# A new repeating order on all engines of a two-layer local-attention kernel, with limits and powers on GpSimd

### What is the reference?

```python
x = x + attention(layernorm(x))          # all 1024 positions, one head of 128
for l in range(2):
    q, k, v = split(shift_token(x) @ wqkv[l], 3)          # 128 -> 3 * 512, 8 heads of 64
    q = q / max(norm(q), 1e-12) * q_scale[l]
    k = k / max(norm(k), 1e-12) * k_scale[l]
    q, k = rotary_xpos(q, k)
    sim = mask(8 * q @ k.T)              # own block of 64 and the one before
    x = x + (softmax(sim) @ v) @ wo[l]
    h = shift_token(x)
    h = (h - mean(h)) / sqrt(var(h) + 1e-5) * ln_g[l] + ln_b[l]
    a, g = split(h @ w1[l] + b1[l], 2)   # 128 -> 2 * 341
    x = x + (a * gelu(g)) @ w2[l] + b2[l]
```

### What does the change do?

- Every engine gets a new order of the repeating round, and new lags. On TensorE the round was w2, q, k, qT, oT, v, up2, pT0, up0, kT, wo, up1, pT1, hnT, sc, hT, pv0, pv1. It is now kT, wo, up2, hnT, pT1, hT, sc, pv0, pv1, w2, qT, k, q, oT, v, up1, pT0, up0. The lags of up0 and up1 differ by one from that of up2, so up2 comes in other rounds than the two.
- The PSUM banks of the steps are dealt out anew, and with them what each step waits for.
- The two limits (the floor under the sums of squares, and the epsilon on the variance) move from VectorE (run_nfl, run_ep) into run_nw on GpSimd, just before the power.
- The last two tiles' seed and Newton steps on VectorE go; GpSimd's power serves them too.
- On GpSimd, km of a tile now comes at the head of the next round instead of at the end of its own.
- Filling and drain are written anew on all engines, and the repeating part of VectorE, ScalarE and GpSimd begins and ends one round later.

The matmuls and their shapes stay as they are. The core of the diff:

```diff
--- before.py
+++ after.py
-AT = dict(w2=10, q=1, k=1, qT=2, oT=4, v=1, up2=8, pT0=3, up0=8, kT=2, wo=4, up1=8, pT1=3, hnT=6, sc=2, hT=0, pv0=3,
-          pv1=3, hnTh=6, vc=1, hTh=0, ex0=2, ex1=2, oTc=3, sqq=0, sqk=0, gl0=7, gl2=7, kTc=1, pTc0=2, gl1=7, pTc1=2,
-          mx0=2, hTl=0, rc0=3, nb0=2, mx1=2, rc1=3, on0=3, nb1=2, on1=3, xo=9, pq=0, pk=0, qTc=1, bn=4, n2=0, u0=7,
-          ag=4, u2=7, x2=3, nfl=0, ep=4, u1=7, hnTl=5, hn=5, qa=0, ka=0, nw=0, km=0, fx=4, Dh=0, Dvb=3,
-          Dh2=5, Dout=12)
-PE_ORDER = ("w2", "q", "k", "qT", "oT", "v", "up2", "pT0", "up0", "kT", "wo", "up1", "pT1", "hnT", "sc", "hT", "pv0",
-            "pv1")
-BANK = dict(w2=3, q=1, k=2, qT=0, oT=4, v=3, up2=5, pT0=6, up0=1, kT=7, wo=4, up1=2, pT1=0, hnT=1, sc=(5, 7), hT=0,
-            pv0=6, pv1=4, S=0, T=4, AV=6, sh=0)
+AT = dict(kT=2, wo=4, up2=8, hnT=6, pT1=3, hT=0, sc=2, pv0=3, pv1=3, w2=9, qT=1, k=0, q=0, oT=3, v=0, up1=7, pT0=2,
+          up0=7, hnTh=6, pTc1=3, hTh=0, vc=1, ex0=2, ex1=2, oTc=3, sqk=0, gl1=7, gl0=7, sqq=0, kTc=1, pTc0=2, gl2=7,
+          mx0=2, hTl=0, nb0=2, rc0=3, rc1=3, mx1=2, on0=3, nb1=2, on1=3, xo=9, pk=0, pq=0, bn=4, qTc=1, u1=7, u0=7,
+          ag=4, x2=3, n2=0, u2=7, hnTl=5, km=1, hn=5, ka=0, qa=0, nw=0, fx=4, Dh=0, Dvb=3, Dh2=5, Dout=12)
+PE_ORDER = ("kT", "wo", "up2", "hnT", "pT1", "hT", "sc", "pv0", "pv1", "w2", "qT", "k", "q", "oT", "v", "up1", "pT0",
+            "up0")
+BANK = dict(kT=7, wo=4, up2=6, hnT=3, pT1=0, hT=2, sc=(4, 7), pv0=1, pv1=3, w2=5, qT=6, k=0, q=2, oT=4, v=5, up1=3,
+            pT0=1, up0=0, S=0, T=4, AV=6, sh=0)
...
-FIRST = dict(pe=10, act=9, dve=9, gp=9, sp=11)
-LAST = dict(pe=30, act=29, dve=29, gp=29, sp=31)
+FIRST = dict(pe=10, act=10, dve=10, gp=10, sp=12)
+LAST = dict(pe=30, act=30, dve=30, gp=30, sp=32)
...
-
             def run_nw(g):
                 s = g % R
                 cols = slice(0 if g < G else 2 * H, 2 * H + 1 if g >= R else 2 * H)
-                need(gp, d_nfl, min(g + 1, G))
-                need(gp, d_ep, g - R + 1)
+                if g >= R:
+                    need(gp, d_ag, g - R + 1)
+                    gp.tensor_scalar(mm[:, s, 2 * H:2 * H + 1], mv2[:, s, 1:2], EPS, 1.0, ALU.add, ALU.mult).then_inc(g_lim, 1)
+                if g < G:
+                    need(gp, d_n2, g + 1)
+                    gp.tensor_scalar(n2[:, s, :], n2[:, s, :], NORM_FLOOR2, 1.0, ALU.max, ALU.mult).then_inc(g_lim, 1)
+                need(gp, g_lim, min(g + 1, G) + max(g - R + 1, 0))
                 need(gp, a_ex0, min(g - R + 1, G))
                 need(gp, a_ex1, min(g - R + 1, G))
                 inverse_root(gp, yy[:, s, cols], mm[:, s, cols], s_newtn, g)
-
-            def run_km(g):
-                s = g % R
-                need(gp, g_ka, g + 1)
-                need(gp, s_newtn, g + 1)
...
-            def run_nfl(g):
-                s = g % R
-                need(dve, d_n2, g + 1)
-                dve.tensor_scalar(n2[:, s, :], n2[:, s, :], NORM_FLOOR2, 1.0, ALU.max, ALU.mult).then_inc(d_nfl, 1)
-
-            def run_ep(g):
-                s = g % R
-                need(dve, d_ag, g + 1)
-                need(dve, s_newtn, g + 1)
-                dve.tensor_scalar(mm[:, s, 2 * H:2 * H + 1], mv2[:, s, 1:2], EPS, 1.0, ALU.add, ALU.mult).then_inc(d_ep, 1)
-
-            def run_sd2(g):
-                s = g % R
-                need(dve, d_ep, g + 1)
-                seed(yy[:, s, 2 * H:2 * H + 1], mm[:, s, 2 * H:2 * H + 1]).then_inc(d_sd2, 1)
...
-            def run_nwd(g):
-                s = g % R
-                y, m = yy[:, s, 2 * H:2 * H + 1], mm[:, s, 2 * H:2 * H + 1]
-                need(dve, d_sd2, g - G + 3)
-                newton_dve(y, m, newt_d[:, :], s_newtd, 9 * (g - G + 2))
...
                 s = g % R
-                need(dve, s_newtd, 9 * (g - G + 3))
+                need(dve, s_newtn, g + R + 1)
                 need(dve, p_hnT, g - 1)
...
```

More of the change, by code:

```diff
@@ L551, in run_hn, with run_ka @@
                                  ALU.add, ALU.mult).then_inc(g_hn, 1)
+            def run_ka(g):
+                s = g % R
+                need(gp, d_pk, g + 1)
+                gp.tensor_tensor(qk[:, s % 2, 1, :], qk[:, s % 2, 1, :], t2[:, 1, :], ALU.add).then_inc(g_ka, 1)
             def run_qa(g):
@@ L811, in run_hnTh, with run_pTc1, run_hTh @@
                 act.activation(hnTh[:, s, :], ps[:, bank("hnT", g), 0:P], ACT.Copy).then_inc(a_hnTh, 1)
+            def run_pTc1(g):
+                need(act, s_xtab, 2 * DEPTH)
+                need(act, p_pT1, g + 1)
+                need(act, p_pv1, g)
+                act.activation(prT[:, 1, :, :], ps[:, bank("pT1", g), :].rearrange("p (c n) -> p c n", c=HP), ACT.Copy).then_inc(a_pTc1, 1)
+            def run_hTh(g):
+                s = g % R
+                need(act, p_hT, g + 1)
+                for product in (p_k, p_q, p_v):
+                    need(act, product, g - R + 1)
+                act.activation(hTh[:, s, :], ps[:, bank("hT", g), 0:P], ACT.Copy).then_inc(a_hTh, 1)
             def run_vc(g):
@@ L930, in step @@
                     run_oTc(g)
+                g, live = at(j, "sqk")
+                if live:
+                    run_sqk(g)
+                g, live = at(j, "gl1")
+                if live and g % 2 == 0:
+                    run_gl1(g)
+                g, live = at(j, "gl0")
+                if live and g % 2 == 0:
+                    run_gl0(g)
                 g, live = at(j, "sqq")
@@ L1008, in _ @@
-            run_pTc1(2)
+            run_vc(4)
+            run_sqk(4)
+            run_hTh(5)
+            run_sqq(4)
+            run_Tc(12)
+            run_oTc(1)
+            run_pTc1(2)
+            run_kTc(3)
+            run_pTc0(2)
+            run_ex(13)
+            run_vc(5)
             run_ex0(3)
+            run_sqq(5)
             run_ex1(3)
             run_sqk(5)
+            run_oTc(2)
+            run_ex(14)
+            run_kTc(4)
+            run_pTc1(3)
+            run_Tc(13)
@@ L1570, in _ @@
-            run_x1(9)
-            run_qTc(0)
-            run_n2(1)
+            run_n2(0)
+            run_pk(1)
+            run_hTl(2)
+            run_pq(1)
+            run_mx(10)
+            run_n2(1)
+            run_x1(8)
+            run_qTc(0)
+            run_mx(11)
+            run_mx0(0)
+            run_nb0(0)
+            run_mx1(0)
+            run_mv(7)
+            run_nb1(0)
+            run_hTl(3)
+            run_qTc(1)
+            run_pk(2)
+            run_pq(2)
+            run_x1(9)
@@ L1573, in _ @@
+            run_n2(2)
+            run_pk(3)
+            run_mx1(1)
+            run_mx0(1)
+            run_nb1(1)
+            run_nb0(1)
+            run_qTc(2)
+            run_rc0(0)
+            run_on0(0)
+            run_pq(3)
+            run_x1(10)
+            run_rc1(0)
+            run_on1(0)
+            run_n2(3)
             run_mv(8)
-            run_nfl(1)
             run_mx(12)
-            run_mx0(0)
-            run_mx1(0)
-            run_nb0(0)
-            run_nb1(0)
-            run_pq(2)
@@ L1600, in _ @@
+            run_nb0(2)
+            run_rc0(1)
+            run_mx1(2)
+            run_x2(0)
+            run_on1(1)
+            run_nb1(2)
+            run_pk(4)
+            run_on0(1)
+            run_pq(4)
+            run_hTl(5)
+            run_qTc(3)
+            run_n2(4)
+            run_bn(0)
+            run_mx(13)
+            run_x1(11)
+            run_mv(9)
+            run_x2(1)
             run_mv(10)
+            run_ag(0)
             run_mv(11)
-            run_mx(13)
-            run_n2(3)
@@ L1695, in _ @@
-            run_mx0(6)
-            run_rc1(5)
-            run_nb0(6)
-            run_mx1(6)
+            run_mx(15)
+            run_x1(13)
+            run_ag(2)
+            run_n2(6)
+            run_mx0(5)
+            run_nb0(5)
+            run_mx1(5)
+            run_rc0(4)
+            run_rc1(4)
+            run_on1(4)
+            run_on0(4)
+            run_nb1(5)
+            run_x2(3)
+            run_pk(7)
+            run_pq(7)
+            run_hnTl(1)
+            run_qTc(6)
@@ L1699, in _ @@
+            run_mv(12)
+            run_x1(14)
+            run_n2(7)
+            run_bn(3)
+            run_hnTl(2)
+            run_x2(4)
+            run_ag(3)
+            run_mx1(6)
+            run_rc1(5)
+            run_mv(13)
+            run_nb1(6)
             run_on1(5)
             run_rc0(5)
-            run_nb1(6)
+            run_mv(14)
+            run_mx0(6)
+            run_nb0(6)
+            run_on0(5)
+            run_hTl(8)
+            run_x1(15)
+            run_mv(15)
@@ L1737, in _ @@
-            run_u1(22)
+            run_u2(0)
+            run_mx0(7)
+            run_nb0(7)
+            run_mx1(7)
+            run_hnTl(3)
+            run_nb1(7)
+            run_rc0(6)
+            run_u1(0)
+            run_qTc(8)
+            run_rc1(6)
+            run_bn(5)
+            run_on0(6)
+            run_on1(6)
+            run_pk(9)
```

(304 more changed lines are left out.)

1598 lines of the change are left out of this document (590 added, 1008 removed).

### What does the profiler show before the change?

The page is one execution under the profiler, slowest core; times in us unless marked ns, Lnnn a source line. Parts: engine busy times, 40 slices in busy tenths (PEclk is TensorE's granted clock), DMA queues, the critical chain, the costliest instruction groups (busy, mean ns, idle before and its releaser), DMA issues.

```text
span 415.7 us, 12264 instructions
## 1 busy us (share of the span) xinstructions
PE 402.8 (97%) x4489; PEld 354.0 (85%) x4489; DVE 345.6 (83%) x946; ACT 325.7 (78%) x693; POOL 284.9 (69%) x268
## 2 busy tenths in 40 slices
PE   3999999999999989999999999999999999999986
PEld 3688888898898979898989888988989898989876
DVE  5785658989888889889898989898898889899675
ACT  2286546579777698988999998989898988988842
POOL 2249883977657878777777777687877778779210
PEclk9989999999999999999999999999999999999999
DMA  8800000210211021211112111221111122221101
GB/s 273 346 3 0 2 17 4 50 43 12 48 34 36 11 63 39 49 43 40 42 42 44 41 41 44 58 46 40 41 41 41 40 50 49 57 65 26 35 13 39
DMA packets 29843, 20.86 MB, mean 50 GB/s; under 512 B 20326, under 2 KB 24550, under 8 KB 29528
## 3 DMA queue, kind: packets, MB, share of 16 engines
q1 hardware_dynamic: 29496, 19.69, 18.8%
q10 hardware_dynamic: 288, 0.39, 0.3%
HBM read 6.43 MB, written 1.05 MB: 18 GB/s over the span
## 4 chain that ended last, share of the span: by engine, by line
PE 94%; DVE 3%; DMA 1%; ACT 1%; issue 1%; POOL 0%; DVEq 0%; POOLq 0%
PE ps L325 10%; PE ps L327 10%; PE ps L326 10%; PE ps L1976 8%; PE ps L2060 7%; PE ps L1965 7%; PE ps L1910 7%; PE ps L1994 6%; PE ps L1903 4%; PE ps L2052 3%; PE ps L2072 3%; PE ps L2022 3%; PE ps L2015 3%; PE ps L2040 3%; PE ps L1959 3%; PE ps L1868 2%
## 5 line engine op out<-in xcount | busy, mean ns | idle before, releaser
L343 POOL TENSOR_TENSOR yy<-mm,minus_half 128x17 f32<-128x17 f32 (+2 forms) x34 | 98.7, 2902 | 48.6 <-DVE mm L1424 36.5
L802 ACT ACTIVATE arena<-ps,arena,yy 128x128 f32<-128x128 f32 x256 | 93.6, 467 | 18.2 <-DVE arena L1285 18.0
L556 POOL TENSOR_TENSOR arena<-arena 128x512 f32<-128x512 f32 x32 | 41.1, 1286 | 20.2 <-DVE arena L1270 20.2
L1280 DVE TENSOR_REDUCE arena<-ps 128x4 f32<-128x512 f32 x64 | 43.9, 687 | 10.2 <-PE ps L1965 10.2
L1267 DVE TENSOR_TENSOR arena<-ps,xtab 128x512 f32<-128x512 f32 x64 | 43.7, 682 | 2.8 <-PE ps L327 2.5
L561 POOL TENSOR_TENSOR arena<-arena 128x512 f32<-128x512 f32 x32 | 41.0, 1282 | 6.1 <-DVE arena L1270 6.0
L325 PE MATMUL ps<-wqkv_h,qh 128*128 128x512 f32 x96 | 43.6, 454 | 0.0
L1270 DVE TENSOR_TENSOR arena<-ps,xtab 128x512 f32<-128x512 f32 x64 | 43.4, 679 | 0.0
L1392 DVE TENSOR_REDUCE mm<-arena 128x16 f32<-128x1024 f32 x32 | 38.6, 1205 | 0.8 <-ACT arena L866 0.6
L1976 PEld LDWEIGHTS ps<-arena 128*64 128x64 f32 x1024 | 33.1, 137 | 6.6 <-issue 3.0
L1976 PE MATMUL ps<-arena 128*64 128x65 f32 x1024 | 38.4, 225 | 0.2 <-ACT arena L910 0.2
(11 more groups left out here) (146 smaller groups left out, 1104.9 us busy)
## 6 DMA issues: line engine op xcount, KB each, us to landing
arena<-arena SPq DMA_DIRECT2D x64, 130.0 KB, 2.3
arena<-in_wqkv SPq DMA_DIRECT2D x1, 1536.0 KB, 12.1
arena<-in_xpos SPq DMA_DIRECT2D x1, 1024.0 KB, 9.2
arena<-xs SPq DMA_DIRECT2D x32, 32.0 KB
out<-x_in SPq DMA_DIRECT2D x16, 64.0 KB, 1.9
arena<-xs SPq DMA_DIRECT2D x32, 31.8 KB
arena<-x2s SPq DMA_DIRECT2D x30, 32.0 KB
arena<-x2s SPq DMA_DIRECT2D x30, 31.8 KB
```

What stands on the lines that cost most here:

```text
L343: gp.tensor_tensor(y, x, minus_half[:, 0:x.shape[1]], ALU.pow).then_inc(done, 1)
L802: last = act.activation(pr[:, s % 2, b, c, :], ps[:, bank("sc", g)[b], c * P:(c + 1) * P], ACT.Exp, bias=nb[:, s, b * HP + c:b * HP + c + ...
L1280: return dve.tensor_reduce(out=mx[:, s, b * HP:(b + 1) * HP], in_=ps[:, bank("sc", g)[b], :].rearrange("p (c n) -> p c n", c=HP), axis=AX. ...
```

### How fast was the old version?

| | us |
|---|---|
| median of three runs | 417.64 |
| the profiled execution's own time | 417.51 |
| its span in the profile | 415.7 |
| TensorE busy (97% of the span) | 402.8 |
| TensorE weight loads (85%) | 354.0 |
| VectorE busy (83%) | 345.6 |
| ScalarE busy (78%) | 325.7 |
| GpSimd busy (69%) | 284.9 |

### What did the forecast say?

The prediction took TensorE to bound the kernel: 417.64 us less 3.8 us for the cheaper place of hT and 0.9 us at the end gave 412.9 us, range 410.0 to 417.0.

### Did it help?

Faster: a run takes 1.1% less time than it did.

The new kernel takes 413.48 us (median of four runs, 413.25 to 413.77) against 417.82 us before: ratio 0.9894, 95% interval 0.9881 to 0.9908, so 4.3 us less. The forecast was 412.9 us.

A forecast was written before the change was run, and what follows sets the result against it.

The forecast's parts named there:

- TensorE bounds the kernel, and only cheaper matmuls or fewer gaps at the ends can help: Repeating part: TensorE busy for all of each 40 us stretch, so only faster matmuls or fewer end gaps shorten it.
- hT pays a change of form on both sides, 0.15 us a tile: TensorE: hT's single transpose between scores and value products takes 0.26 us; placed behind pT1, about 0.15 us a tile goes.
- 3.8 us from this for 32 tiles: Saving from moving hT: 4.8 us at most over 32 tiles, counted as 3.8 since direct passage may keep part.
- 0.9 us from the end, partly covered by other work: Kernel's end: without VectorE's last Newton chain about 1.2 us less, partly covered by TensorE's other work, so 0.9 us.
- The way to the other side, waits for ScalarE's copies: TensorE waits 0.3 us in each of 32 tiles for copies or scaled keys: adds 9.6 us, 422.5 us; slower 0.16.

### Why was the prediction right, and which of its terms weren't?

The measured outcome is 4.3 us less (417.82 to 413.48 us). The main cause is that TensorE does the same matmuls in less time: its busy time fell from 402.8 to 397.8 us, while its idle time rose by 1.1 us. The largest part is shown in the 20 repeating rounds. TensorE no longer goes there from the 64-row tiles of the scores to a full transpose and on to the value products: hT and hnT (two single transposes) together fell from 0.46 to 0.31 us, the round from 9.74 to 9.62 us, 2.4 us in all. With hT alone put back between scores and products the round was 9.83 us and the kernel took 416.3 us. The drain gained 3.2 us: 1.7 us because its matmuls followed each other more closely, 1.5 us because TensorE was idle for 1.2 instead of 2.7 us before its last matmul. In the new drain the powers of the last two tiles run on GpSimd beside VectorE; with Newton steps alone put back on VectorE the kernel took 417.0 us. The filling lost 1.7 us in the profiled runs, where the new kernel met its stretch of low clock at 60 us and the old one at 20 us.

Point by point:

- *TensorE bounds the kernel, and only cheaper matmuls or fewer gaps at the ends can help.* Right. With the two small operations a tile (floor and epsilon) put back on VectorE, the time was 413.7 us against 413.5, the round equal to 0.001 us.
- *hT pays a change of form on both sides, 0.15 us a tile.* Right, also in the old kernel: with hT moved ahead of the scores there, hnT and hT took 0.31 us in every round without a wait. The details differ: hT didn't fall to 0.11 us but to 0.20, as it now makes the passage to the scores that hnT made before; hnT fell to 0.11. With w2 (six long matmuls) as the detour instead of hT, w2 and the qT behind the products grew by 0.15 us together, so it isn't hT's shortness. Both sides show: 0.09 to 0.11 us on the group ahead of the partial tiles, 0.05 to 0.06 us on the first one behind them. The Trainium skill, "TensorEngine Tiling (Array Packing)", Key Properties, says that a change of the tiling mode drains TensorE. These runs agree in part, with 0.15 us as the price of the detour; the direct passage from 64 by 64 to 128 by 64 tiles showed none, as scores (0.97 us) and products (1.08 us) kept their times in both orders.
- *3.8 us from this for 32 tiles.* Too high for what the rounds gave, 2.4 us: there are 20 rounds, not 32, and 0.02 us of each came back in the q, k and v passes, for a reason not found. Filling and drain have an order of their own. In the new drain the matmuls took 1.7 us less as well, which the forecast didn't look at; how much of that is the same kind of passage was not taken apart.
- *0.9 us from the end, partly covered by other work.* The end was mis-sized: the drain gained 3.2 us. I counted one Newton chain (1.9 us against 0.8 us with the limit). In the new drain, with both chains put back right ahead of their users, the second starts only behind the first, TensorE waits 3.3 us for the two tiles, and the time rises by 3.5 us, part of it (about 1.1 us in the profiled run) by a low clock behind the wait. That is the price in the new drain, not the gain over the old one: there the two chains lay apart, from 399.17 and from 404.48 us, and right behind the second TensorE waited for only 0.2 us, then 0.8 us for the copies that the last up products read. By these waits the chain cost the old drain about 1 us at most (an estimate: 0.2 + 0.8), which would fit the 0.9 us. The rest of the 3.2 us came with the new order of the drain, which I had not counted and which needs the powers early, as the 3.5 us show. No run put the old drain's order back alone.
- *Nothing was counted for the filling.* It lost 1.7 us. The first hT now stands where its input is still on the way, and TensorE is idle for 2.28 us, with a granted clock of 0.72 and 0.85 between 60 and 68 us. But the wait alone doesn't make the loss. Two other profiled runs had the same filling and the same wait, with the low clock between 20 and 28 us, where the old kernel had it; they came to the rounds 2 us earlier, about 0.3 us ahead of the old kernel. So by these profiles the loss is the place of the low clock, and with the low clock early the new kernel would take about 2 us less than it did (an estimate from the two pairs of starts). With one block of scores put ahead of the first hT the kernel took 412.3 us, which isn't clearly less.
- *The way to the other side, waits for ScalarE's copies.* It didn't come in the new order, whose TensorE has no wait between 166 and 358 us. It came in three tries in which one operation alone was moved: hT ahead of the scores in the old kernel brought 418.8 us, or 451.4 us with a worse bank, and w2 between scores and products in the new one 432.1 us (421.4 us with another bank, where TensorE waited for VectorE instead). hT put back between scores and products in the new kernel brought no wait. That the new lags, banks and orders of the other engines serve to make room for the cheaper order is argued from these tries; no run took them apart.

The way was forecast rightly, but that the total was so close (412.9 forecast, 413.5 measured) is partly luck: a term too high by 1.4 us and a loss of 1.7 us that was left out met a gain at the end that was 2.3 us larger than counted.

### What carries over to other kernels?

Where TensorE never waits, read the distances between starts of groups: a group that takes longer than the same shape elsewhere can mark a passage between tile forms, and putting groups of partial tiles together saves it, if the PSUM banks allow the move without a wait. Read filling, rounds and drain apart, after allowing for the work that new lags shift between them, and split each into TensorE's busy and idle time before naming a cause. In a drain, count how many serial chains one engine runs one after the other: here two chains of 1.9 us right ahead of their users made TensorE wait 3.3 us.

### What was unexpected?

- A stretch of about 3.5 us with TensorE at half its clock (1.2 of 2.4 GHz: a 128x512 pass started every 0.43 us instead of 0.23) came once in most profiled runs, from 20 to 28 us in some and from 60 to 68 us in others, even for programs that are alike up to there. Two profiled runs with equal programs up to the first repeating round reached it at 163.81 and 165.86 us. The late one is dearer; with the early one, TensorE's wait of 0.9 us for ScalarE at 26 us isn't there. Differences of 2 us between such programs must be read from the rounds, not from the totals.
- One wait of hT for a PSUM bank, 1.24 us in most rounds, cost 33.5 us over 20 rounds, more than the 27.1 us of the waits themselves; from 300 to 340 us the granted clock was 0.91 in that run.
- GpSimd's floor for 128x16 values takes 276 ns and its epsilon for 128x1 values 190 ns, against 233 and 145 ns on VectorE before; beside a power of 2.8 us on average they don't show.
